# Spacing out indirect transfers in the second expert layer of a macaron block on Trainium2

## The chip, the cores and the metric

The kernel runs on one core of a Trainium2 chip. The metric is the device time of one execution in microseconds; the number quoted for a version is the median of its timed runs. A profile is one further execution, recorded by the hardware profiler.

## What is computed

The input is 8 batches of 256 tokens with 128 channels. The block is: a mixture-of-experts feed-forward layer (FFN), an attention layer, and the same FFN again, each behind a layer norm and with a residual.

```python
x = x + 0.5 * _L0_ffn_ref(_layernorm(x), router_w, w1, v1, w2, bias)
x = x + _L0_attn_ref(_layernorm(x), qkv_w, proj_w, proj_b, slopes)
x = x + 0.5 * _L0_ffn_ref(_layernorm(x), router_w, w1, v1, w2, bias)

# inside the FFN: 8 experts, each token uses the two with the highest score
scores = softmax(xt @ router_w)
expert_weights, expert_idx = top_k(scores, 2)
h = gelu(einsum('td,edf->tef', xt, w1)) * einsum('td,edf->tef', xt, v1)
y = einsum('tef,efd->ted', h, w2)
out = sum(expert_weights * y[chosen experts]) + bias
```

The attention has 16 heads of 8 channels, rotary positions and an additive distance bias.

## The kernel before

Tokens are handled as 16 tiles of 128, two per batch. In an FFN each token row is written twice, once per chosen expert, into a DRAM buffer `xs` at a place (`pos`) that sorts rows by expert. The sorted buffer is then worked off in blocks of 128 rows, each with one expert. A block's result rows are scattered to a second DRAM buffer `yp`, in token order again, from which they are loaded and added to the residual `xres` with their gate weights (`combine`, on VectorE).

The second FFN, which the change touches, is split in two groups so that its first blocks can start early. Group 1 holds batches 0 to 5 (`SPLIT = 6`, 31 blocks, buffer `xs[1]`), group 2 holds batches 6 and 7 (15 blocks, buffer `xs[2]`). The 46 blocks run without a break; below, block i counts from 0 at the start of the second FFN, so group 2 begins at block 31. Blocks are loaded and transposed in groups of three.

Each engine has its own instruction queue, written out by hand, and waits for others by semaphores:

- GpSimd (POOL) issues every indirect transfer. `scatter` (L523 to L534) writes row tiles to `xs`, two copies of each, one transfer per tile and copy (L531). Two more transfers per group, in `zero_scatter` (L569 to L579), write rows of zeros behind each expert's last row (L573 and, eight rows at a time, L576). `y_scatter` (L535 to L540) sends one block's result to `yp` (L538). GpSimd also computes the layer norm's `rstd` (`rstd_of`), makes the second copy of normalised rows (`copy_again`, L552), writes row numbers into them (`number_pairs`, L547), and adds the FFN bias to `xres` (`add_ffn_bias`, L593).
- SyncE (SP) loads the blocks (`load`, L418), six ahead. Before a group's first load it passes `rows_there` (L392 on), which waits for all row scatters of that group, for its zeros (`zero_landed`, L402) and for the table that says which block has which expert.
- TensorE (PE) transposes the loaded rows of three blocks (`xbT`, L1462), and per block multiplies them by two weight matrices (`up`, L1472 to L1474), transposes the hidden rows (`hT`, L1483) and multiplies down (`down`, L1490). ScalarE (ACT) applies GELU (L783), copies parts (L763) and copies the result to one of three `ysb` buffers (`y_copy`, L770), for which it waits until the result three blocks earlier has been scattered. VectorE (DVE) does the product (L1156) and the other copy (L1137).

During attention, GpSimd's queue is a loop over batches b = 0 to 7: `scatter2(b - 2)` sends batch b-2's rows of the second FFN, then come pieces for other batches. In the last round, b = 7, its order is `scatter2(5)`, `zero_scatter(1)`, `number_pairs(6)`, `rstd_of(2, 6, ...)`, an iota of `run[2]`, `copy_again(6)`. Behind the loop stands `scatter2(6)`, then the loop over the 46 blocks.

```python
for n in range(FIRST[1], sum(NB)):
    y_scatter(n)
    i = n - FIRST[1]
```

Behind block 0's result stand `number_pairs(7)` and `rstd_of`, behind block 3's `copy_again(7)`, behind blocks 8 and 9 the rows of batch 7, behind block 10 the zeros of group 2, and behind blocks 12 to 15 the four bias adds. The routing of batch 7 (`route_pos`) is VectorE's work at block 8, `zero_rows(2)`, which computes where the zeros of group 2 go, its work at block 9. The first `combine`, which needs the biases, stands at VectorE's block 38.

Of the kernel before, what the change touches and what calls it, by code (L numbers as in the profile page):

```python
# [14 lines left out]
B, N, D = 8, 256, 128  # L15
P = 128
TB = N // P
NT = B * TB
# [28 lines left out]
ZG = 8  # L47
# [30 lines left out]
CHUNKS = [(4, 4), (2, 8)]  # L78


ROUTED = [CHUNKS[0][1], SPLIT, CHUNKS[1][1]]


# [38 lines left out]
def macaron(nc, x, small_w, w1, v1, w2, ffn_bias, proj_b, slopes, ident, dist, dist_t, rope, expert_ids,  # L122
            far, ones_rows, out):
    ctx = ExitStack()
    with ctx:
        ctx.enter_context(nc.allow_low_precision(reason="exact splits"))

        def sb(name, shape, dt=F32):
            return ctx.enter_context(nc.sbuf_tensor(name, shape, dt))

        def sem(name):
            return ctx.enter_context(nc.semaphore(name))

        def sems(name, n):
            return [ctx.enter_context(nc.semaphore(f"{name}{i}")) for i in range(n)]
# [104 lines left out]
        zpos = sb("zpos", [P, 2, 1], U32)  # L240
# [18 lines left out]
        xs = [nc.dram_tensor(f"xs{r}", (BLOCK_ROWS * P + P, XW), F32, kind="Internal").ap() for r in range(3)]  # L259
# [42 lines left out]
        zstep, zero_landed, zmem = sems("zstep", 2), sems("zero_landed", 2), sem("zmem")  # L302
# [3 lines left out]
        scat1, scat2 = sem("scat1"), sems("scat2", 2)  # L306
# [39 lines left out]
        def xn2_twice(b, k):  # L346

            return ((xn2_again_l if b >= SPLIT else xn2_again) if k else xn2)[:, b % 2]
# [162 lines left out]
        def _(pool):  # L511
            def rstd_of(w, c, first_tile, tiles):

                t = slice(first_tile, first_tile + tiles)
                pool.wait_ge(mean_done[w], (c + 1) * tiles)
                nc.gpsimd.tensor_scalar(rstd[:, t], mv[:, t, 1], EPS, None, ALU.add).then_inc(eps_done[w], 1)
                nc.gpsimd.tensor_scalar(nmr[:, t], mv[:, t, 0], -1.0, None, ALU.mult).then_inc(eps_done[w], 1)
                pool.wait_ge(eps_done[w], 2 * c + 2)
                nc.gpsimd.tensor_tensor(rstd[:, t], rstd[:, t], mhalf[:, 0:tiles], ALU.pow).then_inc(rstd_done[w], 1)
                pool.wait_ge(rstd_done[w], c + 1)  # L520
                nc.gpsimd.tensor_tensor(nmr[:, t], nmr[:, t], rstd[:, t], ALU.mult).then_inc(nmr_done[w], 1)

            def scatter(r, c, src, landed, tiles=None):  # L523

                T = CHUNKS[r][0]
                p = 2 if r and c >= SPLIT else r
                pool.wait_ge(pos_done[r], c + r)
                pool.wait_ge(again_done[r], c + r)
                for t in tiles or range(c * T, (c + 1) * T):
                    for k in range(2):  # L530
                        nc.gpsimd.indirect_dma_start(  # L531
                            out=xs[p][:, :], out_offset=bass.IndirectOffsetOnAxis(ap=pos[:, k, t:t + 1], axis=0),
                            in_=src(t, k), in_offset=None).then_inc(landed, 16)
# [21 lines left out]
            def split_qk(b, step):  # L555

                r, rs_ = (rc_e, rsn_e) if b < 2 else (rc, rsn)
                if step == 0:
                    pool.wait_ge(cos_done, b + 1)
                    pool.wait_ge(sin_done, b * 2 + 2)  # L560
                    nc.gpsimd.tensor_tensor(r, r, rs_, ALU.add).then_inc(split_step, 1)
                elif step == 1:
                    pool.wait_ge(split_step, b * 5 + 2)
                    nc.gpsimd.tensor_tensor(r, r, lev[:, 0], ALU.subtract).then_inc(split_step, 1)
                else:
                    pool.wait_ge(split_step, b * 5 + 4)
                    nc.gpsimd.tensor_tensor(lev[:, 2], r, lev[:, 1], ALU.subtract).then_inc(split_step, 1)

            def zero_scatter(p):  # L569
                r, zeros = min(p, 1), zero_rows2 if p else zero_rows1  # L570
                pool.wait_ge(zstep[r], 18 if p == 2 else 9)
                pool.wait_ge(numbered, 4 if p else 3)
                nc.gpsimd.indirect_dma_start(  # L573
                    out=xs[p][:, :], out_offset=bass.IndirectOffsetOnAxis(ap=zpos[:, 0, :], axis=0),
                    in_=zeros[:, ZG, :], in_offset=None).then_inc(zero_landed[r], 16)
                nc.gpsimd.indirect_dma_start(  # L576
                    out=xs[p].rearrange("(g z) d -> g (z d)", z=ZG),
                    out_offset=bass.IndirectOffsetOnAxis(ap=zpos[:, 1, :], axis=0),
                    in_=zeros[:, 0:ZG, :].rearrange("p z w -> p (z w)"), in_offset=None).then_inc(zero_landed[r], 16)  # L579

            def project_bias(b):

                pool.wait_ge(xn_done[1], 2 * b + 2)
                nc.gpsimd.tensor_tensor(xres[:, 2 * b:2 * b + 2, :], xres[:, 2 * b:2 * b + 2, :],
                                        pbias[:, None, :].broadcast_to([P, TB, D]), ALU.add).then_inc(pb_added, 1)

            def add_ffn_bias(r, q):
                if q == 0:
                    if r == 0:
                        nc.gpsimd.tensor_scalar(hbias[:, :], hbias[:, :], 0.5, None, ALU.mult).then_inc(half_done, 1)  # L590
                        pool.wait_ge(half_done, 1)
                pool.wait_ge(xn_done[2 * r], 4 * q + 4)
                nc.gpsimd.tensor_tensor(xres[:, 4 * q:4 * q + 4, :], xres[:, 4 * q:4 * q + 4, :],  # L593
                                        hbias[:, None, :].broadcast_to([P, 4, D]), ALU.add).then_inc(bias_added, 1)
# [43 lines left out]
            for c in range(1, 4):  # L638
                scatter(0, c, lambda t, k: xn1[:, t - DT, k, :], scat1)
# [34 lines left out]
                    split_qk(1, 2)  # L674

            rstd_of(1, 2, 4, TB)
            def scatter2(b, tiles=None):
                scatter(1, b, lambda t, k: xn2_twice(t // TB, k)[:, t % TB, :], scat2[b % 2], tiles)

            for b in range(B):  # L680
                if b + 2 < B:
                    project_bias(b + 2)
                if b >= 2:
                    scatter2(b - 2)
                if b == B - 1:
                    zero_scatter(1)
                if b == 0:
                    rstd_of(1, 3, 6, TB)
                if b + 2 < B:
                    for step in range(3):  # L690
                        split_qk(b + 2, step)
                if b >= 1:
                    number_pairs(b - 1)
                    rstd_of(2, b - 1, 2 * b - 2, TB)
                if b >= 1 and b + 3 < B:
                    rstd_of(1, b + 3, 2 * b + 6, TB)
                if b == B - 2:

                    pool.wait_ge(s2_full, 16 * (B - 2))
                    nc.gpsimd.memset(zero_rows2, 0.0).then_inc(zmem, 1)  # L700
                    pool.wait_ge(zmem, 7)
                    nc.gpsimd.iota(zero_rows2[:, :, D].bitcast(U32), [[1, ZG + 1]], base=SCRAP, channel_multiplier=ZR
                                   ).then_inc(numbered, 1)
                if b == B - 1:

                    pool.wait_ge(s2_full, 16 * (B - 1))
                    nc.gpsimd.iota(run[2][:, 0, :], [[REG, E]], base=0, channel_multiplier=0,
                                   allow_small_or_imprecise_dtypes=True).then_inc(numbered, 1)
                if b >= 1:
                    copy_again(b - 1)  # L710
            scatter2(B - 2)
            for n in range(FIRST[1], sum(NB)):
                y_scatter(n)
                i = n - FIRST[1]
                if i == 0:
                    number_pairs(B - 1)
                    rstd_of(2, B - 1, 2 * B - 2, TB)
                if i == 3:
                    copy_again(B - 1)
                if 8 <= i < 10:  # L720
                    scatter2(B - 1, [NT - 2 + i - 8])
                if i == 10:
                    zero_scatter(2)
                if 12 <= i < 16:
                    add_ffn_bias(1, i - 12)


        @block.scalar
# [240 lines left out]
        def _(dve):  # L969
# [51 lines left out]
            def block_table(p, step):  # L1021
# [3 lines left out]
                if step == 0:  # L1025
                    dve.wait_ge(rt[r], rt_at(r, ROUTED[p], 0))
                    nc.vector.tensor_tensor(T.tgt, end[:, :, None].broadcast_to([P, E, 16]), thr[:, :, :], ALU.is_gt
# [25 lines left out]
            def zero_rows(p):  # L1053


                r, at = min(p, 1), 9 if p == 2 else 0
                dve.wait_ge(rt[r], rt_at(r, ROUTED[p], 0))
                if p:
# [706 lines left out]
```

## Time and profile before

| quantity | value |
| --- | --- |
| median of 3 timed runs | 485.16 us (484.56 to 487.63) |
| profiled execution, span from first to last instruction | 502.7 us |
| TensorE busy in the span | 441.0 us (88%) |
| VectorE, ScalarE, GpSimd busy | 311.2, 248.2, 237.4 us |
| mean granted TensorE clock, share of full speed | 0.966 |

The profile gives no total for its execution other than its span. Times in the rows below are microseconds from the span's start. A matmul's start is recorded, its end is modelled. The work is laid out in time as follows: first FFN up to about 200 us, attention up to 373 us, second FFN from 374 us on.

### The profile page before, as it was taken

The page shows a single profiled execution, that of the slowest core. Times are in us where ns is not written, and L with a number is a line of the kernel's source. Part 1 is how long each engine was busy: PE and PEld are TensorE (multiplying, and loading weights), DVE is VectorE, ACT ScalarE, POOL GpSimd, SP SyncE. Part 2 cuts the span into 40 slices and gives each one's busy share as a digit, 9 for nine tenths or more (in the row PEclk, how much of TensorE's full clock was granted, in tenths as well). Part 3 has the DMA queues.
Part 4 walks back from the last instruction along what each step waited for, and adds up shares of the span by engine and source line. Part 5 has one row for each costly group of instructions (what it writes and reads, how often), then busy time and mean ns, then how long its engine had stood idle before and what let it go on. Part 6 is the DMA issues. An engine that isn't in the chain of part 4 may idle for free.

```text
span 502.7 us, 10906 instructions
## 1 busy us (share of the span) xinstructions
PE 441.0 (88%) x3447; PEld 369.0 (73%) x3447; DVE 311.2 (62%) x935; ACT 248.2 (49%) x585; POOL 237.4 (47%) x321
## 2 busy tenths in 40 slices
PE   1998859899999898699999999999779969999990
PEld 1877648788899775577777777777459958888880
DVE  3765645976867485295959586756526744544672
ACT  4744434436444456255556565555465524554541
POOL 7365658556453413044454545432525467534441
PEclk9999959999999999899999999999999989999997
DMA  8971111122331010230212120200112223122522
GB/s 236 290 116 38 48 58 33 50 75 75 91 85 54 30 48 15 71 85 17 60 50 61 47 63 30 64 24 3 70 37 61 64 60 96 53 65 72 171 80 78
DMA packets 50633, 35.51 MB, mean 71 GB/s; under 512 B 5754, under 2 KB 47706, under 8 KB 50538
## 3 DMA queue, kind: packets, MB, share of 16 engines
q1 hardware_dynamic: 45140, 23.90, 18.9%
q0 software_dynamic: 4784, 10.54, 6.3%
q8 instruction: 30, 0.49, 0.4%
q10 hardware_dynamic: 656, 0.40, 0.3%
q14 instruction: 23, 0.19, 0.1%
HBM read 15.37 MB, written 13.01 MB: 56 GB/s over the span
## 4 chain that ended last, share of the span: by engine, by line
PE 65%; DVE 9%; issue 8%; ACT 5%; POOL 4%; DMA 3%; another core or an unknown queue 2%; ACTq 1%; SPq 1%; POOLq 0%; DVEq 0%
PE bank L1490 9%; PE bank L1483 6%; PE bank L1587 5%; PE bank L1472 5%; PE bank L1473 4%; PE bank L1474 4%; PE bank L1626 4%; PE bank L1611 4%; PE bank L1444 3%; PE bank L1590 2%; PE bank L1591 2%; PE bank L1462 2%; PE bank L1614 2%; PE bank L1434 2%
## 5 line engine op out<-in xcount | busy, mean ns | idle before, releaser
L538 POOL DMA_INDIRECT yp<-scr,dest x77 | 76.5, 994 | 90.8 <-ACT scr L770 71.1
L877 ACT ACTIVATE stage<-bank 128x512 f32<-128x512 f32 x128 | 74.6, 597 | 72.6 <-PE bank L1615 63.7
L1263 DVE TENSOR_REDUCE nm<-bank 128x2 f32<-128x512 f32 x128 | 84.0, 685 | 38.4 <-PE bank L1591 35.8
L1490 PE MATMUL bank<-wd,scr 128*128 (+1 forms) x462 | 64.9, 277 | 1.3 <-ACT scr L763 1.3
L1472 PE MATMUL bank<-wu,xbT 128*128 x154 | 63.1, 410 | 2.1 <-DVE xbT L1129 1.8
L1137 DVE COPY scr<-bank 128x256 f32<-128x256 f32 x77 | 32.5, 422 | 51.5 <-PE bank L1483 22.8
L1490 PEld LDWEIGHTS bank<-wd,scr 128*128 128x128 f32 (+1 forms) x462 | 60.7, 193 | 1.8 <-issue 1.7
L1587 PE MATMUL bank<-qk_rows 126*128 126x256 bf16 x256 | 50.8, 280 | 4.9 <-DMA qk_rows<-lev 4.2
L1611 PE MATMUL bank<-qk_rows 128*128 128x256 bf16 x256 | 50.3, 279 | 3.7 <-DMA qk_rows<-wd 3.0
L1473 PE MATMUL bank<-wu,xbT 128*128 x154 | 50.8, 330 | 0.0
L1474 PE MATMUL bank<-wu,xbT 128*128 x154 | 50.8, 330 | 0.0
L783 ACT ACTIVATE scr<-bank 128x352 f32<-128x352 f32 x77 | 35.7, 463 | 29.1 <-PE bank L1474 21.7
L1483 PE MATMUL bank<-idn,scr 128*128 128x128 f32 (+1 forms) x231 | 40.1, 283 | 10.0 <-ACT scr L770 8.7
L1614 PE MATMUL bank<-near_hi,idn_r 128*128 128x256 f32 x128 | 47.3, 369 | 0.0
L1590 PE MATMUL bank<-near_hi,idn_r 128*128 128x256 f32 x128 | 47.0, 367 | 0.0
L1156 DVE TENSOR_TENSOR scr<-bank,scr 128x352 f32<-128x352 f32 x77 | 40.1, 521 | 9.4 <-ACT scr L783 2.1
L763 ACT ACTIVATE scr<-bank 96x128 f32<-96x128 f32 x77 | 21.0, 273 | 47.9 <-DVE scr L1137 33.9
L1483 PEld LDWEIGHTS bank<-idn,scr 128*128 128x128 f32 (+1 forms) x231 | 25.1, 138 | 23.0 <-issue 14.7
L1615 PE MATMUL bank<-near_lo,idn_r 128*128 128x256 f32 x128 | 36.0, 281 | 0.0
L1591 PE MATMUL bank<-near_lo,idn_r 128*128 128x256 f32 x128 | 35.8, 280 | 0.0
L531 POOL DMA_INDIRECT xs<-qk_rows,pos x28 | 27.4, 980 | 15.9 <-issue 9.9
L1626 PE MATMUL bank<-stage,vaug 128*9 128x256 f32 x512 | 34.2, 385 | 0.4 <-ACT stage L877 0.4
(218 smaller groups left out, 949.3 us busy)
## 6 DMA issues: line engine op xcount, KB each, us to landing
qk_rows<-lev SPq DMA_DIRECT2D x96, 64.0 KB
scr<-xs SPq DMA_DIRECT2D x77, 64.5 KB
stage<-yp SPq DMA_DIRECT2D x8, 256.0 KB, 3.2
scr<-yp SPq DMA_DIRECT2D x6, 256.0 KB, 3.1
stage<-in_w SPq DMA_DIRECT2D x8, 176.0 KB, 3.4
stage<-in_v SPq DMA_DIRECT2D x8, 176.0 KB, 4.3
xs<-qk_rows SPq DMA_DIRECT2D x3, 451.5 KB
yp<-scr,dest POOLq DMA_INDIRECT x77
```

The lines of the kernel that those rows point to most:

```text
L538: nc.gpsimd.indirect_dma_start(out=yp[PHASE[n]][:, :], out_offset=bass.IndirectOffsetOnAxis(ap=dest[:, n:n + 1], axis=0), in_=ysb[:, n % Y ...
L877: nc.scalar.activation(probs[:, g % RING, kt, 2 * (hp % 2):2 * (hp % 2) + 2, :], psS2[(b * 16 + j) % 3][:, :].rearrange("p (h n) -> p h n" ...
L1263: nc.vector.tensor_reduce(nm[:, qt, 2 * hp:2 * hp + 2], psS1[i % 2][:, :].rearrange("p (h n) -> p h n", h=2), AX.X, ALU.max, negate=True). ...
L1472: nc.tensor.matmul(dst, hi, moving(n, a), start=True, stop=False)
L1473: nc.tensor.matmul(dst, lo, moving(n, a), start=False, stop=False)
L1474: nc.tensor.matmul(dst, hi, moving(n, a + 2 * F), start=False, stop=True).then_inc(done, 1)
L1483: i = nc.tensor.transpose(ph[n % len(ph)][0:w, k * P:(k + 1) * P], hid[:, n % 2, f:f + w], idn[:, :])
L1490: i = nc.tensor.matmul(ph[n % len(ph)][:, 3 * P:4 * P], hTs[0:w, n % 2, k * P:(k + 1) * P], wd[0:w, bass.ds(experts[n], 1), k, :].rearrang ...
L1587: nc.tensor.matmul(o[:, j * N:(j + 1) * N], qs[b % RING][0:S1_ROWS, h, qt * P:(qt + 1) * P], ks[b % RING][0:S1_ROWS, h, :], start=(j == 0) ...
L1590: nc.tensor.matmul(o, idn_r[:, :], near_hi[0][:, 2 * hp:2 * hp + 2, :], start=False, stop=False)
L1611: nc.tensor.matmul(o[:, a * N:(a + 1) * N], ks[b % RING][0:S2_ROWS, h, kt * P:(kt + 1) * P], qs[b % RING][0:S2_ROWS, h, :], start=(a == 0) ...
L1614: nc.tensor.matmul(o, idn_r[:, :], near_hi[1][:, 2 * hp:2 * hp + 2, :], start=False, stop=False)
```

## The change

The two row scatters per tile can now be issued one at a time (`copies`), and so can the two transfers of `zero_scatter` (`parts`). Two small tables say where they go. The rows of batches 6 and 7, eight transfers, stand singly behind the results of blocks 2, 4, ..., 16; the two zero transfers of group 2 behind blocks 18 and 20; the bias adds behind blocks 22 to 25. The zeros of group 1 move within the last attention round, from behind `scatter2(5)` to the end of the round, behind `copy_again(6)`.

```diff
+LATE_ROWS = {2 + 2 * j: (j // 2, j % 2) for j in range(8)}
+LATE_ZEROS = {18: [0], 20: [1]}
...
-            def scatter(r, c, src, landed, tiles=None):
+            def scatter(r, c, src, landed, tiles=None, copies=range(2)):
...
-                    for k in range(2):
+                    for k in copies:
...
-            def zero_scatter(p):
+            def zero_scatter(p, parts=range(2)):
...
             for b in range(B):
                 if b + 2 < B:
                     project_bias(b + 2)
                 if b >= 2:
                     scatter2(b - 2)
-                if b == B - 1:
-                    zero_scatter(1)
...
                 if b >= 1:
                     copy_again(b - 1)
-            scatter2(B - 2)
+                if b == B - 1:
+                    zero_scatter(1)
             for n in range(FIRST[1], sum(NB)):
                 y_scatter(n)
...
-                if 8 <= i < 10:
-                    scatter2(B - 1, [NT - 2 + i - 8])
-                if i == 10:
-                    zero_scatter(2)
-                if 12 <= i < 16:
-                    add_ffn_bias(1, i - 12)
+                if i in LATE_ROWS:
+                    t, k = LATE_ROWS[i]
+                    scatter2(B - 2 + t // TB, [NT - 4 + t], [k])
+                if i in LATE_ZEROS:
+                    zero_scatter(2, LATE_ZEROS[i])
+                if 22 <= i < 26:
+                    add_ffn_bias(1, i - 22)
```

On GpSimd, the end of the last attention round reads as follows before (`xs1` and `xs2` are the sorted buffers of groups 1 and 2, `zpos` the zeros' places, `xn2` the normalised rows, the part of `qk_rows` in the COPY their second copy).

```order
L531 DMA xs1<-xn2,pos 19712x129
L531 DMA xs1<-scr,pos 19712x129
L573 DMA xs1<-qk_rows,zpos 19712x129
L576 DMA xs1<-qk_rows,zpos 2464x1032
L547 IOTA xn2 128x2
...
L521 TENSOR_TENSOR nmr<-nmr,rstd 128x2
L707 IOTA qk_rows 128x8
L552 COPY qk_rows<-xn2 128x2x128
L531 DMA xs2<-xn2,pos 19712x129
```

And the same place in the changed kernel:

```order
L533 DMA xs1<-xn2,pos 19712x129
L533 DMA xs1<-scr,pos 19712x129
L549 IOTA xn2 128x2
...
L523 TENSOR_TENSOR nmr<-nmr,rstd 128x2
L709 IOTA qk_rows 128x8
L554 COPY qk_rows<-xn2 128x2x128
L576 DMA xs1<-qk_rows,zpos 19712x129
L580 DMA xs1<-qk_rows,zpos 2464x1032
L540 DMA yp1<-scr,dest 6144x128
```

The two zero transfers have moved behind the COPY, and batch 6's four row scatters have left.

On GpSimd in the second FFN, from block 4's result on, before (`yp1` takes group 1's results):

```order
L538 DMA yp1<-scr,dest 6144x128 x5
L531 DMA xs2<-xn2,pos 19712x129
L531 DMA xs2<-qk_rows,pos 19712x129
L538 DMA yp1<-scr,dest 6144x128
L531 DMA xs2<-xn2,pos 19712x129
L531 DMA xs2<-qk_rows,pos 19712x129
L538 DMA yp1<-scr,dest 6144x128
L573 DMA xs2<-qk_rows,zpos 19712x129
L576 DMA xs2<-qk_rows,zpos 2464x1032
L538 DMA yp1<-scr,dest 6144x128 x2
```

And the same place in the changed kernel, where two results and one row scatter alternate up to block 16:

```order
L540 DMA yp1<-scr,dest 6144x128
L533 DMA xs2<-qk_rows,pos 19712x129
L540 DMA yp1<-scr,dest 6144x128 x2
L533 DMA xs2<-xn2,pos 19712x129
L540 DMA yp1<-scr,dest 6144x128 x2
...
L576 DMA xs2<-qk_rows,zpos 19712x129
L540 DMA yp1<-scr,dest 6144x128 x2
L580 DMA xs2<-qk_rows,zpos 2464x1032
```

Where two row scatters stood between two results, one now stands behind every second result.

## Rows read from the trace of the kernel before

**Rows 1.** The page, busy time of each engine.
```profile
PE 441.0 (88%) x3447; PEld 369.0 (73%) x3447; DVE 311.2 (62%) x935; ACT 248.2 (49%) x585; POOL 237.4 (47%) x321
```
**Rows 2.** Stretches: length, busy us by engine, granted clock, DMA share, GB/s.
```profile
404.00:407.00 3.00, 2.41 (x17) 1.89 (x15) 0.45 (x2) 0.74 (x2) 2.35 (x3) 1.00 0.38 97
407.00:411.00 4.00, 0.00 (x0) 0.00 (x0) 1.45 (x5) 0.47 (x3) 1.92 (x2) 0.88 0.15 49
411.00:417.00 6.00, 5.78 (x24) 5.64 (x25) 2.01 (x5) 2.02 (x7) 3.83 (x4) 0.51 0.33 116
```
**Rows 3.** The chain that ended last around the stop: start, us, what; TensorE's own row.
```profile
405.80 2.58 issue
408.40 2.38 another core or an unknown queue
411.23 0.87 PE L1483 MATMUL bank<-idn,scr 128*128 128x128 f32 x3 [4.39 <-ACT scr L770]
```
**Rows 4.** GpSimd in order of time: start us, us, engine, line, operation [idle before].
```profile
402.22 0.96 POOL L538 DMA_INDIRECT yp<-scr,dest  x1 [1.56 <-ACT scr L770]
403.48 0.96 POOL L531 DMA_INDIRECT xs<-xn,pos  x1 [0.30 <-issue]
...
408.53 0.96 POOL L531 DMA_INDIRECT xs<-qk_rows,pos  x1 [0.30 <-issue]
411.36 0.96 POOL L538 DMA_INDIRECT yp<-scr,dest  x1 [1.86 <-ACT scr L770]
```
**Rows 5.** ScalarE's result copies of blocks 9, 12 and 15.
```profile
404.26 0.28 ACT L770 ACTIVATE scr<-bank 128x128 f32<-128x128 f32 x1 [0.64 <-PE bank L1490]
...
417.87 0.28 ACT L770 ACTIVATE scr<-bank 128x128 f32<-128x128 f32 x1 [0.68 <-PE bank L1490]
...
424.65 0.28 ACT L770 ACTIVATE scr<-bank 128x128 f32<-128x128 f32 x1 [0.42 <-PE bank L1490]
```
**Rows 6.** TensorE's wait in the last attention batch, and the stretch behind it.
```profile
362.42 1.22 PE L1650 MATMUL bank<-wsm,scr 128*128 128x128 f32 x4 [2.55 <-issue]
...
362.00:366.00 4.00, 3.58 (x25) 2.12 (x25) 1.12 (x5) 1.45 (x4) 1.49 (x6) 0.57 0.33 132
```
**Rows 7.** A run of four row scatters on GpSimd, first and last, and its stretch.
```profile
332.69 1.10 POOL L531 DMA_INDIRECT xs<-xn,pos  x1 [7.68 <-DVE pos L1015]
...
336.63 0.96 POOL L531 DMA_INDIRECT xs<-scr,pos  x1 [0.30 <-issue]
...
332.00:340.00 8.00, 8.00 (x77) 6.50 (x75) 4.70 (x10) 4.06 (x8) 4.22 (x6) 1.00 0.10 33
```
**Rows 8.** The second zero transfer, SyncE's first three loads, and copy_again.
```profile
361.38 0.96 POOL L576 DMA_INDIRECT xs<-qk_rows,zpos  x1 [0.30 <-issue]
...
365.59 1.53 SPq L418 DMA_DIRECT2D scr<-xs  x3
...
368.56 0.40 POOL L552 COPY qk_rows<-xn 128x256 f32<-128x256 f32 x1 [1.92 <-ACT xn L736]
```
**Rows 9.** Bytes moved from 365 to 369 us, in 40 slices of 0.1 us.
```profile
GB/s 0 0 0 0 0 0 0 0 0 0 0 0 0 0 0 21 103 181 134 155 67 21 88 155 134 134 119 36 77 206 155 47 67 67 16 0 21 119 212 170
```
**Rows 10.** TensorE's first rows of the second FFN, and the stretch behind them.
```profile
373.93 0.52 PE L1462 MATMUL bank<-idn,scr 128*128 128x128 f32 x3 [0.35 <-issue]
375.71 0.51 PE L1472 MATMUL bank<-wu,xbT 128*128 x1 [1.26 <-DVE xbT L1129]
...
376.00:379.00 3.00, 3.00 (x13) 2.93 (x13) 0.92 (x3) 0.74 (x2) 2.11 (x3) 0.50 0.51 118
```
**Rows 11.** Waits in the first FFN, 27 to 76 us: in total, times, longest.
```profile
ACT scr L842 <- remote: 14.6, 3, 7.0
```
**Rows 12.** Instruction loads: DMA queues from 405.5 to 407 and 391.5 to 393.5 us.
```profile
q8 instruction: 1, 0.02, 4.2%
...
q8 instruction: 1, 0.02, 2.7%
```
**Rows 13.** Block 20's result copy, and SyncE's loads from 437 to 444 us.
```profile
436.11 0.28 ACT L770 ACTIVATE scr<-bank 128x128 f32<-128x128 f32 x1 [0.18 <-PE bank L1490]
...
436.82 7.13 SPq L418 DMA_DIRECT2D scr<-xs  x2
```

More of the change, by code:

```diff
@@ L572, in zero_scatter @@
                 pool.wait_ge(numbered, 4 if p else 3)
[L573 to L579, printed above, removed]
+                if 0 in parts:
+                    nc.gpsimd.indirect_dma_start(
+                        out=xs[p][:, :], out_offset=bass.IndirectOffsetOnAxis(ap=zpos[:, 0, :], axis=0),
+                        in_=zeros[:, ZG, :], in_offset=None).then_inc(zero_landed[r], 16)
+                if 1 in parts:
+                    nc.gpsimd.indirect_dma_start(
+                        out=xs[p].rearrange("(g z) d -> g (z d)", z=ZG),
+                        out_offset=bass.IndirectOffsetOnAxis(ap=zpos[:, 1, :], axis=0),
+                        in_=zeros[:, 0:ZG, :].rearrange("p z w -> p (z w)"), in_offset=None).then_inc(zero_landed[r], 16)
             def project_bias(b):
@@ L676, in _, with scatter2 @@
             rstd_of(1, 2, 4, TB)
-            def scatter2(b, tiles=None):
-                scatter(1, b, lambda t, k: xn2_twice(t // TB, k)[:, t % TB, :], scat2[b % 2], tiles)
+            def scatter2(b, tiles=None, copies=range(2)):
+                scatter(1, b, lambda t, k: xn2_twice(t // TB, k)[:, t % TB, :], scat2[b % 2], tiles, copies)
             for b in range(B):
```

## The prediction

> **What bounds the kernel now.** I read the page first [rows 1]: TensorE is busy for 88% of the span and no other engine for more than 62%, so the end is set by TensorE's order of work, and a microsecond counts where TensorE stands still. The profiled span is 502.7 us, while the timed runs have a median of 485.16 us: the recorded execution is 17.5 us longer even before anything around its span is counted. That difference decides this case, and I come back to it.
>
> Then I looked for places where TensorE stands still near the edited code. The table of stretches shows one in the second FFN [rows 2]: between 407 and 411 us it has no matmul, and from 411 to 417 us its granted clock is 0.51, the lower of its two levels (1.2 GHz). The chain of waits [rows 3] names nobody: "issue" and "another core or an unknown queue". GpSimd's timeline [rows 4] shows what ran at the time: six indirect transfers back to back, from 402.22 to 409.49 us, each 0.96 us with 0.30 us between. ScalarE's result copies, one per block, give the price [rows 5]: three blocks from 404.26 to 417.87 us take 13.61 us, three later ones (417.87 to 424.65) 6.78 us. So this stop and the clock after it cost 6.83 us.
>
> A second stop is in the last attention batch [rows 6]: TensorE waits 2.55 us, unnamed, before 362.42 us. GpSimd had then issued four row scatters and the two transfers of `zero_scatter(1)` in one run, again six. The clock averages 0.57 from 362 to 366 us; that is about 3.4 of 4 us at the half level, or 1.7 us of full-speed work lost. The stop costs 2.55 + 1.7 = 4.2 us. Runs of only four row scatters do no such thing: in 332 to 340 us TensorE is busy 8.00 of 8 us at full clock [rows 7].
>
> **The change part by part.** *The late rows and zeros.* Ten transfers are moved, none added: four leave the gap ahead of the first block result, four leave blocks 8 and 9, two leave block 10, and they return singly behind blocks 2, 4, ... 20. Each costs GpSimd 0.96 + 0.30 = 1.26 us [rows 4]. Two blocks last 4.3 to 4.6 us [rows 5], and three transfers (two results, one other) need 3.8 us, so GpSimd keeps up. No run exceeds two or three, and the stop of 6.83 us should leave the recorded execution. The four that left the front cost nothing there: they ran while TensorE worked on its first blocks. No new wait comes with them: batch 6's places are known before block 2, and batch 7's (`route_pos` at block 8) before block 10.
>
> *The biases* (four adds) run behind blocks 22 to 25 instead of 12 to 15. Their first reader is `combine` at block 38, twelve blocks on. Zero; with that cover gone it would be one block's 2.1 us at most.
>
> *`zero_scatter(1)` moved behind `copy_again(6)`.* The run of six becomes a run of four, so 4.2 us should leave the record. But it is now queued behind `number_pairs(6)`, `rstd_of(2, 6)` (which waits for VectorE's statistics), and `copy_again(6)`, which waits for ScalarE's normalised rows. SyncE is waited for here: it may load no row of the second FFN before these zeros have landed. `copy_again(6)` starts at 368.56 and ends at 368.96 [rows 8]. The working, with durations from the same rows:
> first zero transfer at 368.96 + 0.30 = 369.26; the second at + 1.26 = 370.52; from the second's start to SyncE's first load 365.59 - 361.38 = 4.21, so that load is at 374.73; from the first load's issue until the first three have landed 368.5 - 365.59 = 2.9 [rows 9] (the bytes moved fall to nothing for a slice at 368.6 us, before the second group's loads), so the first group is there at 377.6 us.
> Before, TensorE began to transpose that group at 373.93 [rows 10], over 5 us after it had landed. Now it waits to 377.6: **3.7 us later**. Nothing covers it: the last attention pieces (`out_T`, `att_T`, `project`) stand behind the first blocks in TensorE's order. If the cover held after all, the term would be 0.
>
> *The clock at this start.* It is low in 376 to 379 us already (0.50) [rows 10], after a 1.3 us wait. A wait longer by 3.7 us can keep it low longer. In the stop of the second FFN, 4.39 us of standing still was followed by a low stretch of nearly 6 us [rows 2]. The nearest bounds are 0 and 2 us; I take 1.0 us.
>
> **The sum, against the profiled execution:** -6.83 - 4.2 + 3.7 + 1.0 = -6.3 us, a span near 496.4 us.
>
> **Against the timed runs** I don't take that sum. Timed runs are 17.5 us shorter than the recorded one, and so something in the record does not exist in them. All engines' named work is regular; what looks foreign are the unnamed waits. The largest: 14.6 us of ScalarE "remote" in three waits in the first FFN [rows 11], under runs of eight to ten indirect transfers, 2.55 us at 359.87 and 4.39 us at 406.8. They add up to 21.5 us, and 17.5 is 81% of it. My reading is that recording makes most of these waits. If the timed runs hold 19% of the 11.0 us, the change gains 2.1 there and the sum is +2.6; if they hold none it is +4.7, for the 3.7 us are an ordinary dependency and stay in both. I take the middle, **+3.6 us: 488.8 us**.
>
> The Trainium skill (SBUF — State Buffer, "two separate sides") has a rule on this: engine ports and DMA ports are disjoint, and "A DMA cannot be slowed by a compute op, and vice versa." By that rule the runs of scatters can't slow TensorE in themselves, and the sum would be the +4.7 alone; the recorded rows, where six in a row do stand beside a stop, speak against it.
>
> **The rivals.**
> *Faster: the stops are real.* If a run of six transfers holds up TensorE's signals in timed runs as well, all 11.0 us count, and the sum is -6.3: 478.9 us. For it: both stops begin some transfers into a run and end with it, and runs of four show none [rows 7]. Against: the missing 17.5 us would then have to lie in uniform work. It decides from about 43% of the stops being real (0.43 x 11.0 = 4.7).
> *No start delay.* If in timed runs the zeros land faster than in the record, or TensorE reaches its first transpose later, the 3.7 us are hidden and only a little of the stops is gained: 485.16 - 1 = 484 us. For it: two unknown latencies make up 7.1 us of the path. Against: they would have to halve.
> *The stop is something else.* A 16 KB instruction load of 1 us on queue q8 falls into the stop [rows 12]. If this made it, spacing the scatters would change nothing: 485.16 + 3.7 + 1.0 to 2.0 = 489.9 to 490.9 us, 490.4 in the middle. Against: the same load at 392 us stops nobody. The Trainium skill (Runtime: NRT & Kernel Launch, "Instruction fetch mechanics") also says that such loads are mostly hidden.
> *The last zeros come late.* Block 20's result is copied by 436.39 (436.11 + 0.28) [rows 13]; the second late zero transfer starts 1.3 us later and SyncE can go on 4.2 us after that, at 441.9. It issued the load behind that gate at 443.6 (436.82 + 7.13 - 0.33). The margin is 1.7 us; if it is missed by 2 us, 490.8 us.
>
> **How the numbers follow.** Forecast 0.45 (its own range 486.5 to 491), stops real 0.20, no start delay 0.15, stop something else 0.15, late zeros 0.05. A measurement here can tell about 1%, 4.85 us. Faster by over 1% (below 480.3): 0.20, all of the first rival. Slower by over 1% (above 490.0): 0.12 of the forecast, 0.10 and 0.03 of the last two, 0.25. The rest, 0.55, is within 1%. The range of 479.5 to 491.0 us leaves out half of the first rival and the far ends of the slow ones.
>
> **What would show it.** In the profile after: TensorE's first transpose of the second FFN waits for a row load by some 4 us (right) or not at all (the start term is wrong); `zero_scatter(1)` stands directly behind the COPY of `copy_again`; no block of the second FFN takes over 3 us between result copies. The span should drop to about 496 us while the timed median rises. If span and median fall together by 5 us or more, my reading of the 17.5 us was wrong; if the unnamed waits stay with the scatters spaced out, so was their tie to runs of transfers.

## The result and the profile after

The changed kernel has a median of 489.51 us (488.32 to 492.78, 14 runs); the kernel before, measured beside it, 484.28 us (481.57 to 488.01, 14 runs). The ratio is 1.0114, with a 95% interval of 1.0091 to 1.0137: it is slower, by about 5.5 us of 484.

The recorded execution went the other way. The page of the changed kernel:

```profile
span 487.2 us, 10912 instructions
PE 435.6 (89%) x3447; PEld 366.2 (75%) x3447; DVE 313.1 (64%) x935; ACT 248.4 (51%) x585; POOL 237.7 (49%) x321
```

The span fell from 502.7 to 487.2 us while the timed runs rose. Whoever compares the two pages alone reads a gain of 15.5 us where there is a loss of over 5.

Where the loss comes from is plain in the place that the prediction named. GpSimd's timeline at the end of the last attention round (start us, us, engine, line, operation, idle before):

```profile
348.51 1.21 POOL L533 DMA_INDIRECT xs<-scr,pos  x1 [0.30 <-issue]
...
352.58 0.24 POOL L518 TENSOR_SCALAR rstd<-mv 128x2 f32<-128x2 f32 x1 [2.61 <-DVE mv L980]
...
355.25 0.40 POOL L554 COPY qk_rows<-xn 128x256 f32<-128x256 f32 x1 [0.94 <-ACT xn L740]
356.01 1.10 POOL L576 DMA_INDIRECT xs<-qk_rows,zpos  x1 [0.36 <-issue]
357.42 0.96 POOL L580 DMA_INDIRECT xs<-qk_rows,zpos  x1 [0.30 <-issue]
```

Two waits for other engines, 2.61 and 0.94 us, now stand between the row scatters and the zeros. The chain of waits goes on from there, in order of time:

```profile
357.42 3.35 DMA xs<-qk_rows,zpos
...
360.90 0.47 SPq L353
...
361.63 0.35 SPq L420
...
362.83 1.85 DMA scr<-xs
364.68 0.24 issue
364.92 0.89 PE bank L1466 x3
```

From the second zero transfer to TensorE's first transpose there are 7.5 us: landing, SyncE's table load, three block loads. TensorE's own rows, and the stretches around them (length, busy us by engine, granted clock, DMA share, GB/s), answer to [rows 10]:

```profile
364.92 0.88 PE L1466 MATMUL bank<-idn,scr 128*128 128x128 f32 x3 [4.67 <-DMA scr<-xs]
367.05 0.66 PE L1476 MATMUL bank<-wu,xbT 128*128 x1 [1.26 <-DVE xbT L1133]
```

```profile
360.00:365.00 5.00, 0.33 (x8) 0.25 (x5) 0.59 (x4) 0.77 (x2) 0.00 (x0) 0.95 0.23 68
365.00:371.00 6.00, 4.74 (x18) 4.21 (x19) 1.77 (x6) 2.29 (x4) 0.00 (x0) 0.50 0.26 63
```

The wait ahead of the first transpose is 4.67 us where it was 0.35, released by the row load, and the clock behind it is at its lower level for all of 365 to 371 us. After that nothing is lost: from 373 to 440 us TensorE is busy 66.41 of 67 us.

```profile
373.00:440.00 67.00, 66.41 (x479) 59.13 (x478) 39.74 (x121) 34.93 (x102) 44.77 (x50) 1.00 0.25 73
```

### The profile page after: what moved, and what is told of

It reads as the page before. It is cut to its first block, busy times and chain, and to the rows that moved or that the text cites. A ratio compares the mean times of both kernels' runs of the same rounds, so it can differ in the third digit from the quotient of the medians.

```text
span 487.2 us, 10912 instructions
## 1 busy us (share of the span) xinstructions
PE 435.6 (89%) x3447; PEld 366.2 (75%) x3447; DVE 313.1 (64%) x935; ACT 248.4 (51%) x585; POOL 237.7 (49%) x321
## 4 chain that ended last, share of the span: by engine, by line
PE 59%; DVE 7%; issue 5%; ACT 4%; DMA 4%; POOL 3%; SPq 2%; ACTq 1%; POOLq 0%; DVEq 0%
PE bank L1494 9%; PE bank L1487 6%; PE bank L1591 5%; PE bank L1476 5%; PE bank L1477 5%; PE bank L1478 5%; PE bank L1615 4%; PE bank L1630 3%; PE bank L1594 3%; PE bank L1595 2%; PE bank L1466 2%; PE bank L1618 2%; PE bank L1619 2%; DMA qk_rows<-wd 2%; ACTq L874 1%
## 5 line engine op out<-in xcount | busy, mean ns | idle before, releaser
L774 ACT ACTIVATE scr<-bank 128x128 f32<-128x128 f32 x77 | 21.3, 277 | 24.3 <-PE bank L1494 24.3
```

## The experiments

Two questions had to be settled: which part of the change costs, and whether the unnamed waits of the first recording, on which a rival rested, exist in timed runs at all. The ratios below are to the kernel before, measured beside each variant on the same chip; 95% intervals stand in brackets.

**The kernel before, recorded again.** No edit.

> The kernel before, unchanged, recorded once more. Theory (the unnamed waits belong to one recording, not to the kernel): time ratio 1.000, and a recorded span well below 502.7 us, near 483 us, without the 2.55 and 4.39 us waits of TensorE under runs of six indirect transfers. Rival (the waits come with runs of transfers): a span near 500 us again with the same waits at the same blocks, and ratio 1.000 too.

Measured: 485.41 us, ratio 1.0021 (0.9990 to 1.0052), span 479.5 us. The unnamed waits are gone. In the first FFN, 27 to 76 us, ScalarE's waits (in total, times, longest) are ordinary waits for TensorE, against the "remote" of [rows 11]:

```profile
ACT scr L842 <- PE bank L1436: 22.2, 19, 3.6
```

In the second FFN the same six transfers run back to back behind block 8, and TensorE has no stop of 4.39 us [rows 3]. At 348.55 us, where it had waited 2.55 us [rows 6], it waits 0.49:

```profile
348.55 0.71 PE L1650 MATMUL bank<-wsm,scr 128*128 128x128 f32 x4 [0.49 <-ACT scr L888]
```

So the span of 502.7 us was one recording's. The bursts do leave a small, real stop, which the first recording had hidden under the large one. GpSimd's timeline, ScalarE's result copy of block 14, and TensorE's row:

```profile
395.34 0.96 POOL L576 DMA_INDIRECT xs<-qk_rows,zpos  x1 [0.30 <-issue]
396.60 0.96 POOL L538 DMA_INDIRECT yp<-scr,dest  x1 [0.30 <-issue]
```

```profile
399.14 0.28 ACT L770 ACTIVATE scr<-bank 128x128 f32<-128x128 f32 x1 [1.00 <-DMA yp<-scr,dest]
```

```profile
399.56 0.52 PE L1483 MATMUL bank<-idn,scr 128*128 128x128 f32 x3 [0.80 <-ACT scr L770]
```

With four row scatters and two zero transfers between them, the block results queue up on GpSimd. A result buffer is not free when its turn comes: ScalarE waits 1.00 us for a result scatter to land, and TensorE 0.80 for ScalarE. The record of the next variant, which keeps the bursts too, has the same pair of waits.

**Only the zeros of group 1 moved.**

```diff
 # the kernel before
                 if b >= 2:
                     scatter2(b - 2)
-                if b == B - 1:
-                    zero_scatter(1)
...
                 if b >= 1:
                     copy_again(b - 1)
+                if b == B - 1:
+                    zero_scatter(1)
             scatter2(B - 2)
```

> The kernel before, with one edit only: the zeros of group 1 stand behind copy_again(6), as in the change; the late rows stay in bursts. Theory (the start of the second FFN waits for these zeros, and that is the whole loss): +4.3 us of wait plus 0.9 to 1.7 us of lower clock, about +5.2 us, ratio 1.011. Rival (the loss comes from the spacing of the late rows): 1.000.

Measured: 490.56 us, ratio 1.0137 (1.0098 to 1.0175), span 487.9 us. This one edit gives the whole loss; that it gives somewhat more is within the intervals (1.0091 to 1.0137 for the change). The first transpose waits as in the changed kernel:

```profile
363.82 0.87 PE L1462 MATMUL bank<-idn,scr 128*128 128x128 f32 x3 [4.84 <-DMA scr<-xs]
```

**Only the rows spaced.**

```diff
 # the changed kernel
                 if b >= 2:
                     scatter2(b - 2)
+                if b == B - 1:
+                    zero_scatter(1)
...
-                if b == B - 1:
-                    zero_scatter(1)
```

> The changed kernel with the zeros of group 1 back behind scatter2(5), where they were; late rows, late zeros and biases stay as in the change. Theory: no start wait; without real stops under runs of six the spacing is worth at most 1 us, so ratio 0.998 to 1.000. Rival (the stops under runs of transfers exist in timed runs and are removed): up to -6.8 us, ratio 0.986. Second rival (spacing costs): above 1.003.

Measured: 483.82 us, ratio 0.9978 (0.9948 to 1.0008), span 481.1 us. No loss, and a point estimate of -1.1 us, though the interval takes in 1. In its record between 368 and 455 us ScalarE's result copies wait for TensorE alone and TensorE never for a result copy: the 0.80 us stop is gone. The rival that promised 6.8 us falls.

**The zeros behind the numbers.**

```diff
 # the changed kernel
                 if b >= 1:
                     number_pairs(b - 1)
+                    if b == B - 1:
+                        zero_scatter(1)
                     rstd_of(2, b - 1, 2 * b - 2, TB)
...
-                if b == B - 1:
-                    zero_scatter(1)
```

> The changed kernel with the zeros of group 1 directly behind number_pairs(6), ahead of rstd_of(2, 6). They are then issued some 6 us earlier than in the change, apart from the four row scatters by only two short instructions. Theory (slack): the zeros land before the block loads are needed, start wait 0, ratio as for only_rows_spaced within 0.003. Rival (any move of the zeros out of the run costs): some of the +5.2 us stays, ratio 1.003 or more.

Measured: 483.21 us, ratio 0.9964 (0.9935 to 0.9992), span 480.8 us. The zeros are out before the first wait in GpSimd's queue, and TensorE waits 0.35 us as before the change:

```profile
350.25 0.95 POOL L580 DMA_INDIRECT xs<-qk_rows,zpos  x1 [0.30 <-issue]
351.27 0.25 POOL L518 TENSOR_SCALAR rstd<-mv 128x2 f32<-128x2 f32 x1
```

```profile
359.20 0.52 PE L1466 MATMUL bank<-idn,scr 128*128 128x128 f32 x3 [0.35 <-issue]
```

With the rest of the change kept, this is faster than both kernels: by 0.36% against the one before, at the edge of what was measured, and by 1.5% against the change (0.9964 / 1.0114 = 0.985, two ratios measured at different times).

**The zeros ahead of the copy**, a smaller dose of lateness.

```diff
 # the changed kernel
+                if b == B - 1:
+                    zero_scatter(1)
                 if b >= 1:
                     copy_again(b - 1)
-                if b == B - 1:
-                    zero_scatter(1)
```

> The changed kernel with the zeros of group 1 ahead of copy_again(6), behind the iota of run[2]: they are then issued at about 354.6 instead of 356.0 us of the changed kernel's record, 1.4 us earlier. Theory (each microsecond of the zeros' lateness is one of TensorE's wait): TensorE's wait for the row load falls from 4.67 to about 3.3 us, the span by 1.4 us, ratio near 1.008. Rival (only whether the zeros are late counts, by the clock): wait lower but ratio 1.011 as in the change.

Measured: 488.41 us, ratio 1.0066 (1.0032 to 1.0099). TensorE's wait is 3.39 us, 1.28 less than in the changed kernel:

```profile
362.73 0.61 PE L1466 MATMUL bank<-idn,scr 128*128 128x128 f32 x3 [3.39 <-DMA scr<-xs]
```

The dose works on the wait as expected. In every recording where TensorE's first transpose waits for these zeros, it starts 7.5 to 7.7 us behind the second zero transfer: 7.50 here (362.73 - 355.23) and in the changed kernel, 7.68 in only_zeros_moved. The ratio moved the right way, by 2.3 us for a dose of 1.28 us; the intervals (1.0032 to 1.0099 and 1.0091 to 1.0137) are too wide to tell the size. The recorded span did not follow (487.7 us), because this record has a second wait for a row load, in group 2, which the changed kernel's has not:

```profile
456.88 0.52 PE L1466 MATMUL bank<-idn,scr 128*128 128x128 f32 x3 [2.20 <-DMA scr<-xs]
```

The same transposes wait 0.40 to 0.56 us in three other recordings, of kernels with and without the late zeros, and not at all in the rest. It is not tied to the dose; its cause stays open.

**The clock kept up.**

```diff
 # the changed kernel, TensorE, ahead of the first transposes of the second FFN
+                if r == 1:
+                    for _ in range(32):
+                        nc.tensor.matmul(bank[0][:, :].rearrange("p (h n) -> p h n", h=2)[:, :, 0:P], idn_r[:, :],
+                                         near_hi[0][:, 0:2, :], start=True, stop=True)
                 pe.wait_ge(tab[r], 10)
                 xbT(GROUP_OF[first])
```

> The changed kernel with 32 matmuls of 256 columns on TensorE ahead of its first transpose of the second FFN, into a bank that holds nothing then; some 3.9 us of work inside the 4.67 us of wait. Their results are not used. Theory (the low clock behind the long wait is part of the loss): the stretch at the lower clock behind the wait shrinks from 6.9 to about 3.4 us as in the kernel before, 1.7 us less span, ratio near 1.008. Rival (the clock costs nothing there because other engines' steps set the pace): ratio 1.011 unchanged.

Measured: 488.03 us, ratio 1.0073 (1.0038 to 1.0109), span 484.5 us. TensorE's rows in the wait, and the stretch behind it:

```profile
359.60 4.04 PE L1501 MATMUL bank<-near_hi,idn_r 128*128 128x256 f32 x32
364.43 0.52 PE L1466 MATMUL bank<-idn,scr 128*128 128x128 f32 x3 [0.79 <-DMA scr<-xs]
366.21 0.42 PE L1476 MATMUL bank<-wu,xbT 128*128 x1 [1.26 <-DVE xbT L1133]
```

```profile
366.00:372.00 6.00, 5.79 (x44) 5.63 (x45) 3.99 (x15) 3.44 (x9) 0.00 (x0) 1.00 0.14 37
```

The row load still comes at the same time (364.4 us against 364.9), but the clock stays up. What this is worth in these two records can be read in the copies of block 9's result, counted from the first up matmul: 395.46 - 367.05 = 28.41 us in the changed kernel, 392.68 - 366.21 = 26.47 us here, 1.9 us less. The timed runs agree in size (1.0073 against 1.0114, or 2.0 us), with intervals that just overlap.

```profile
392.68 0.28 ACT L774 ACTIVATE scr<-bank 128x128 f32<-128x128 f32 x1 [0.18 <-PE bank L1494]
```

```profile
395.46 0.28 ACT L774 ACTIVATE scr<-bank 128x128 f32<-128x128 f32 x1 [0.17 <-PE bank L1494]
```

The first of these two rows is from this kernel, the second from the changed one.

**The late zeros too late.**

```diff
 # zeros_behind_numbers
-LATE_ZEROS = {18: [0], 20: [1]}
+LATE_ZEROS = {24: [0], 26: [1]}
```

> zeros_behind_numbers with the two zero transfers of group 2 behind blocks 24 and 26 instead of 18 and 20. Theory (the gate of group 2 works like that of group 1): SyncE's first load behind the gate moves from 421.9 to about 433.9 us, its group lands 2.9 us later, TensorE needs it at 431.0: a wait of 5.8 us, and 1 to 2 us of lower clock; ratio to before about 1.009 to 1.012. Rival (loads have slack enough): below 1.000.

Measured: 492.44 us, ratio 1.0152 (1.0099 to 1.0204), span 492.0 us. The gate of group 2 is of the same kind, but the wait is 8.05 us rather than 5.8:

```profile
441.06 0.88 PE L1466 MATMUL bank<-idn,scr 128*128 128x128 f32 x3 [8.05 <-DMA scr<-xs]
```

```profile
430.97 1.29 POOL L597 TENSOR_TENSOR xres<-xres,hbias 128x512 f32<-128x512 f32 x1
432.43 0.98 POOL L540 DMA_INDIRECT yp<-scr,dest  x1 [0.17 <-issue]
433.72 0.96 POOL L580 DMA_INDIRECT xs<-qk_rows,zpos  x1 [0.30 <-issue]
```

My expectation had left out that the bias adds, 1.29 us each, now stand among the blocks 22 to 25 ahead of the second zero transfer. The copy of block 26's result ends at 429.74 us, and 1.3 us behind that the second zero transfer would have started at 431.0; it started at 433.72, 2.7 us later. From there to the first transpose it is 7.34 us, nearly as at group 1's gate. In the change itself the late zeros stand ahead of the biases, and group 2's first transposes wait for nothing.

**The start filled.**

```diff
 # zeros_behind_numbers, TensorE, between the first transposes and the first up matmul
                 xbT(GROUP_OF[first])
+                if r == 1:
+                    for _ in range(9):
+                        nc.tensor.matmul(bank[0][:, :].rearrange("p (h n) -> p h n", h=2)[:, :, 0:P], idn_r[:, :],
+                                         near_hi[0][:, 0:2, :], start=True, stop=True)
```

> zeros_behind_numbers with 9 matmuls of 256 columns (about 1.1 us) between TensorE's first transposes of the second FFN and its first up matmul, where it waits 1.26 us; results unused. Theory (a wait of 1.3 us is what lowers the clock for 3.4 us there): clock stays up, up to 1.7 us less, ratio to before 0.993. Rival (the clock falls for the light work before): ratio 0.996 as without them, or above it if the filler delays the first up matmul.

Measured: 482.78 us, ratio 0.9967 (0.9937 to 0.9997), span 481.7 us: no different from zeros_behind_numbers (0.9964). In its record the clock did stay up at the start (1.00 from 362.7 to 366.7 us, against 0.57 from 361 to 365 us in zeros_behind_numbers), and block 9's copy comes 26.5 us behind the first up matmul instead of 28.1. The timed runs show nothing of these 1.6 us, but with intervals of about 1.5 us to either side they can't rule them out. The repeated recording of the kernel before has the clock up there without any filler, so whether it falls behind a wait of 1.3 us differs from one execution to the next; how often it does in the timed runs, no run here shows.

## Why the prediction was right

**The direction and the mechanism.** The forecast was +3.6 us; the runs gave +5.2 between the medians and 5.5 by the ratio. The step that carried it, the zeros of group 1 queued behind `rstd_of` and `copy_again` and SyncE's gate behind them, is shown by only_zeros_moved (the loss without the rest), only_rows_spaced (the rest without the loss), and two more places for the same two transfers. TensorE's first transpose follows the second of them by 7.50 us in the changed kernel and by 7.50 to 7.68 us in the variants that wait for them.

**The start wait** was put at 3.7 us. It is 4.67 - 0.35 = 4.3. The working took 0.30 us between the COPY and the first zero transfer; it was 0.36, and the first transfer took 1.41 us from start to start instead of 1.26. From the second transfer's start to the first transpose it was 7.5 us where I had 7.1.

**The clock** was put at 1.0 us. Behind the long wait it is worth 1.9 us against a clock that stays up, by clock_kept_up. But the kernel before can lose this itself: up to block 9's copy the first recording takes 404.26 - 375.71 = 28.55 us, the second, whose clock stayed up, 26.43. Three variants start without the long wait and without a filler (only_rows_spaced, zeros_behind_numbers, late_zeros_too_late). All three have the low clock there and take 27.9 to 28.1 us, against 28.41 in the changed kernel. The term is therefore between nothing and 1.9 us, depending on the execution that the changed kernel is compared with, and the 1.0 us was at most 1.0 off. The timed runs of clock_kept_up speak for the upper end, with intervals that overlap those of the change; the size stays open.

**The unnamed waits.** The inference from 502.7 against 485.16 us, that the stops of 2.55 and 4.39 us were mostly of the recording, was right and decided the sign: by the sum against the profiled execution the forecast would have been -6.3 us. Two details were off. I had kept 0 to 2.1 us of real gain from them; what spacing really removes is another wait, the 0.80 us behind crowded result scatters, which no row of the first recording showed. So the 1.1 us taken off for them (4.7 to 3.6) lies near the truth by luck.

And I had called it an effect of recording in general. Nine further recordings, the changed kernel's among them, don't show it: it was one execution, and what disturbed it stays open. In these nine the recorded execution was itself timed, 1.9 to 2.2 us above its span, so the first recording stood some 19.4 us above the timed median rather than 17.5. The span after was forecast near 496 us and came out at 487.2, because that sum left the first FFN's 14.6 us of unnamed waits in, and they were gone too. The first recording's stops lay under runs of indirect transfers, yet the same runs in before_again pass without them, so the runs by themselves were not the cause.

**The Trainium skill's rule** on the two sides of SBUF (SBUF — State Buffer, "two separate sides") was on the side of the measurement here: in before_again TensorE is busy 47.69 of 49 us from 27 to 76 us, under the first FFN's runs of transfers, where it was busy 39.76 in the first recording. The runs show this outcome, not the ports themselves. What the transfers do cost comes by a semaphore: a buffer that is not free in time (the 0.80 us).

**The rivals.** "The stops are real" fell with before_again and only_rows_spaced. "No start delay" fell with the 4.67 us. "The stop is something else" predicted 489.9 to 490.9 us, close to the measured time, but for a stop that should have stayed; it did not. "The last zeros come late" did not happen at block 20, where the changed kernel's group 2 starts without a wait; late_zeros_too_late shows that six blocks later it does.

Put together from pieces of the records, the loss is +4.3 (wait), up to +1.9 (clock), -0.8 (the small stop removed), at most 5.4 us, against 5.2 to 5.5 measured. Against a kernel before that starts at the low clock too, the clock term is at most 0.5 and the sum about 4 us or less, below the 4.4 to 6.6 us of the measured interval. So the wait is shown as the main part of the loss, and how much of the rest is the clock stays open.

## What to carry to other kernels

When a burst on an in-order queue is split, look up what each piece gates before choosing where it goes: these two zero transfers held back every load of the next stage, and the two places ahead of the next wait in the queue cost nothing that was measured (ratios 0.9978 and 0.9964 with the rest of the change kept), while both places behind that wait did (1.0066 and 1.0114). Before working out a gain from a recorded stop, compare the recorded span with the timed runs; where the span is longer and the stop has no named releaser, record the same kernel again. And a wait of several microseconds on TensorE can cost more than its length, here up to 1.9 us on top of 4.3.

## What the runs showed that I had not expected

A recorded span can be 23 us above another recording of the same kernel (502.7 and 479.5 us) with timed runs of 484 to 485 us both times. Adding 32 useless matmuls to the changed kernel made it faster (ratio 1.0073 against 1.0114 to the same kernel before, the intervals just overlapping), since they kept the clock up through a wait that had to be waited anyway. And whether a wait of 1.3 us lowers the clock behind it differs between executions: it did in four recordings out of five, with 0.50 in [rows 10], and did not in the second recording of the kernel before.

```profile
360.00:366.00 6.00, 5.60 (x42) 5.44 (x43) 4.00 (x15) 3.44 (x8) 3.75 (x4) 1.00 0.34 83
```

This last row is from that second recording, around its first up matmul at 360.40 us.
